# Column scores two groups at a time, the first norm's application on ScalarE, and one chain of small operations for both layer norms

**Profile.** One profiled execution on the slowest core, in us unless ns is written; L12 is line 12 of the kernel. 1 busy time (PEld: TensorE's weight loads), 2 busy tenths in 40 slices (PEclk: granted clock), 3 DMA queues, 4 the chain that ended last, 5 costly groups with the idle time before them and its releaser, 6 DMA issues.

```text
span 213.0 us, 7513 instructions
## 1 busy us (share of the span) xinstructions
PE 177.6 (83%) x2884; PEld 118.6 (56%) x2886; DVE 175.1 (82%) x348; ACT 147.3 (69%) x311; POOL 137.7 (65%) x300
## 2 busy tenths in 40 slices
PE   4899999991998998989998999999977875493680
PEld 1357776760775765667675676677753432133670
DVE  3378898864989999999999889898623699996894
ACT  3357696791576676777777779787747999916940
POOL 7764777871788878888778788766321566510782
PEclk9999999996697899999999999999999999999557
DMA  5466656655225334243646552430000000000255
GB/s 146 86 138 101 102 114 108 139 116 99 61 47 107 82 74 95 61 110 77 118 105 52 119 79 54 88 64 5 5 0 0 3 0 0 0 0 3 74 171 150
DMA packets 48979, 15.71 MB, mean 74 GB/s; under 512 B 35824, under 2 KB 48944, under 8 KB 48944
## 3 DMA queue, kind: packets, MB, share of 16 engines
q1 hardware_dynamic: 48944, 15.23, 34.7%
HBM read 4.74 MB, written 2.10 MB: 32 GB/s over the span
## 4 chain that ended last, share of the span: by engine, by line
POOL 30%; PE 20%; DVE 17%; issue 16%; ACT 12%; DMA 4%; SPq 0%; POOLq 0%; ACTq 0%; another core or an unknown queue 0%; DVEq 0%
POOL v_pad L383 5%; POOL q_parts L418 5%; POOL x L432 4%; PE psum L627 4%; ACT ctx_sb L549 4%; DVE q_norm L848 4%; DVE neg_max L820 4%; POOL rstd L395 4%; PE psum L618 4%; PE psum L655 4%; POOL rstd L406 4%; PE psum L740 3%; POOL k_parts L412 3%; ACT q_parts L503 2%; ACT hi L572 2%
## 5 line engine op out<-in xcount | busy, mean ns | idle before, releaser
L820 DVE TENSOR_REDUCE neg_max<-psum 128x4 bf16<-128x512 f32 x128 | 84.9, 682 | 4.9 <-PE psum L627 4.7
L481 ACT ACTIVATE probs<-psum 128x512 f32<-128x512 f32 x128 | 72.5, 595 | 6.7 <-PE psum L632 6.5
L618 PE MATMUL psum<-ident_b,neg_max 128*128 128x128 bf16 x512 | 51.0, 223 | 6.8 <-DVE neg_max L820 5.0
L627 PE MATMUL psum<-k_stack,q_stack 32*128 32x128 f16 x512 | 50.8, 219 | 0.6 <-DMA q_stack<-q_parts 0.6
L632 PE MATMUL psum<-q_stack,k_stack 32*128 32x128 f16 x512 | 50.8, 219 | 0.0
L618 PEld LDWEIGHTS psum<-ident_b,neg_max 128*128 128x128 bf16 x512 | 31.9, 99 | 22.7 <-DVE neg_max L820 9.7
L503 ACT ACTIVATE q_parts<-q_norm 128x256 f16<-128x256 f32 x32 | 13.3, 416 | 36.8 <-DVE q_norm L848 36.7
L627 PEld LDWEIGHTS psum<-k_stack,q_stack 32*128 32x128 f16 x512 | 28.6, 93 | 15.2 <-issue 2.5
L655 PE MATMUL psum<-probs,v_pad 128*32 128x128 f32 x1024 | 36.3, 285 | 0.0
L655 PEld LDWEIGHTS psum<-probs,v_pad 128*32 128x32 f32 x1024 | 27.2, 113 | 3.8 <-issue 0.6
L418 POOL TENSOR_TENSOR q_parts<-q_norm,q_parts 128x256 f16<-128x256 f32 x32 | 21.6, 675 | 11.8 <-ACT q_parts L503 11.8
(11 more groups left out here) (85 smaller groups left out, 256.6 us busy)
## 6 DMA issues: line engine op xcount, KB each, us to landing
x_sb<-in_x_dram SPq DMA_DIRECT2D x16, 128.0 KB, 2.4
ctx_sb<-in_ctx_dram SPq DMA_DIRECT2D x16, 128.0 KB, 2.6
out_dram<-x SPq DMA_DIRECT2D x8, 256.0 KB, 2.3
k_stack<-k_parts SPq DMA_TRANSPOSE x32, 2.6
q_stack<-q_parts SPq DMA_TRANSPOSE x32, 2.5
w_dn<-in_L_ffn_w_down_dram SPq DMA_DIRECT2D x1, 176.0 KB, 3.4
w_gu<-in_L_ffn_w_gate_dram SPq DMA_DIRECT2D x1, 128.0 KB, 3.0
w_gu<-in_L_ffn_w_up_dram SPq DMA_DIRECT2D x1, 128.0 KB, 3.8
```

Of the source, the lines that this page charges most:

```text
L481: act.activation(probs[:, pb, (g + 1) % NG, :], col_scores[cb % 3], ACT.Exp, scale=SCALE).then_inc(exped, 1)
L618: pe.matmul(bank[:, t * S:(t + 1) * S], neg_max[:, gs, t:t + 1].to_broadcast([P, P]), ident_b[:, :], start=(t == 0), stop=False, skip_grou ...
L627: return pe.matmul(row_scores[(NG * b + g) % 3][:, t * S:(t + 1) * S], q_stack[group, b % STACKS, t, :], k_stack[group, b % STACKS, t, :], ...
L820: dve.tensor_reduce(neg_max[:, g, :], row_scores[(NG * b + g) % 3].rearrange("q (t k) -> q t k", t=NT), AX.X, ALU.max, negate=True).then_i ...
```

**Starting point.**

| | before |
|---|---|
| time, median of 2 runs | 215.13 us (214.79 to 215.47) |
| profiled execution | 214.79 us, span 213.0 us, mean granted clock 0.946 |
| PE busy | 177.6 us (83%) |
| VectorE (DVE) busy | 175.1 us (82%) |
| ScalarE (ACT) busy | 147.3 us (69%) |
| GpSimd (POOL) busy | 137.7 us (65%) |
| chain that ended last | POOL 30%, PE 20%, DVE 17%, issue 16%, ACT 12%, DMA 4% |

**Computes.**

```python
# x, ctx: (32, 128, 128) f32; 16 heads of 8; weights (352, 128) and (128, 352)
x = x + xattn(layernorm(x), ctx, ctx)
#   scores = q k^T / sqrt(8); attn = softmax(scores) @ v, for each of 16 heads
x = x + ffn(layernorm(x), ...)
#   act_fake_quant: scale = sigmoid(clip) * max|x| / 127 over the whole tensor,
#                   clip(round(x / scale), -128, 127) * scale
#   weight_fake_quant: the same with one scale for each row
#   h = act_fake_quant(silu(xq @ wg^T) * (xq @ wu^T)); out = h @ wd^T
```

**Change tried.**

- TensorE: a step has two halves. In each it issues the biases of two groups, then the row and column scores of two groups. All column scores belong to the batch before (so far the last group's were of the batch at hand). Groups are taken in the order 1, 0, 3, 2. Probabilities times V stand behind the first half, for the batch two back, the transposes behind the second half. The weights are turned one step later.
- ScalarE makes q_norm and the coarse part of q, each directly from x, with the reciprocal deviation as scale and the shifted mean as bias; VectorE no longer makes q_norm. The order of its other work in a step changes.
- GpSimd: one chain (variance, negated mean, power, shift) takes the statistics of two batches for the first norm and of two for the second at once. V is padded, and the residual added, later in its step.
- VectorE divides one step later, behind the second row maximum, and takes the second norm's statistics behind the fourth.

```diff
+        def turned_group(n):
+
+            return n + 1 - 2 * (n % 2)
+
...
-        LEAD, LAG = 3, 4
+        LEAD, LAG = 3, 5
         FILL = 8
-        WEIGHTS = 8
+        WEIGHTS = 12
         AHEAD = 2
-        WARM = {-2: (8, 0, 0, 0), -1: (12, 0, 0, 0), 0: (0, 2, 2, 3), 1: (2, 2, 1, 1)}
+        WARM = {-2: (8, 0), -1: (12, 0), 0: (0, 4), 1: (4, 2)}
         SCALE_WARM, QUANT_WARM, SPREAD_WARM = 16, 4, 18
...
+            def normalise(m):
+
+                first = 0 if m < NB // 2 else 2
+                last = 4 if m >= 4 else 2
+                if last > first:
+                    part = slice(first, last)
+                    wait(pool, normed, 2 * m)
+                    wait(pool, stats1, min(m + 1, NB // 2))
+                    wait(pool, stats2, m - 3)
+                    pool.tensor_scalar(var_eps[:, part], bn[:, m % 2, part, 2], 1.0 / D, EPS, ALU.mult,
+                                       ALU.add).then_inc(moments, 1)
+                    pool.tensor_scalar(neg_mean[:, part], bn[:, m % 2, part, 1], -1.0, 0.0, ALU.mult,
+                                       ALU.add).then_inc(moments, 1)
+                    pool.wait_ge(moments, 2 * m + 2)
+                    wait(pool, q_normed, min(2 * (m - 1), NB))
+                    wait(pool, q_hi, min(2 * (m - 1), NB))
+                    wait(pool, y_done, 2 * (m - 5))
+                    pool.tensor_tensor(rstd[:, m % 2, part], var_eps[:, part], minus_half[:, part],
+                                       ALU.pow).then_inc(normed, 1)
+                    pool.wait_ge(normed, 2 * m + 1)
+                    pool.tensor_tensor(shift[:, m % 2, part], neg_mean[:, part], rstd[:, m % 2, part],
+                                       ALU.mult).then_inc(normed, 1)
...
-                if pa == 0 and exists(ja, pa, NB):
-                    pool.wait_ge(stats1, ja + 1)
-                    pool.tensor_scalar(ve1[:, :], bn1[:, ja % 2, 2:6:3], 1.0 / D, EPS, ALU.mult,
-                                       ALU.add).then_inc(var1, 1)
-                    pool.wait_ge(var1, ja + 1)
-                    pool.tensor_tensor(rstd1[:, :], ve1[:, :], minus_half[:, :], ALU.pow).then_inc(rstd1_done, 1)
...
-                jc, pc = later(j, p, -4)
-                if p == 0 and exists(jc, pc, NB):
-                    pool.wait_ge(stats2, jc + 1)
-                    pool.tensor_scalar(ve2[:, :], bn2[:, jc % 2, 2:6:3], 1.0 / D, EPS, ALU.mult,
-                                       ALU.add).then_inc(var2, 1)
-                    pool.tensor_scalar(neg_mean2[:, :], bn2[:, jc % 2, 1:5:3], -1.0, 0.0, ALU.mult,
-                                       ALU.add).then_inc(var2, 1)
-                    pool.wait_ge(var2, 2 * jc + 2)
-                    wait(pool, y_done, 2 * jc)
-                    pool.tensor_tensor(rstd2[:, :], ve2[:, :], minus_half[:, :], ALU.pow).then_inc(rstd2_done, 1)
-                    pool.wait_ge(rstd2_done, 2 * jc + 1)
-                    pool.tensor_tensor(shift2[:, :], neg_mean2[:, :], rstd2[:, :], ALU.mult).then_inc(rstd2_done, 1)
...
+                    pool.wait_ge(q_normed, a + 1)
                     pool.wait_ge(q_hi, a + 1)
...
-                jr, pr = later(j, p, -2)
+                jv, pv = later(j, p, -1)
+                v = number(jv, pv)
+                if exists(jv, pv, NB):
+                    wait_load(pool, ctx_here, jv)
+                    wait(pool, pv_done, v - 1)
+
+                    vp = v_pad[:, pv].rearrange("k (u s) w -> k u s w", s=2)
+                    for s in range(2):
+                        pool.tensor_tensor(
+                            vp[:, :, s, s * DK:(s + 1) * DK],
+                            ctx_sb[:, v, :].rearrange("k (u s d) -> k u s d", s=2, d=DK)[:, :, s, :],
+                            ones_tile[:, 0:D // 2].rearrange("k (u d) -> k u d", d=DK), ALU.mult).then_inc(v_padded, 1)
+
+                jr, pr = later(j, p, -3)
                 r = number(jr, pr)
                 if exists(jr, pr, NB) and not is_batch(jr, pr, NB - 1):
                     pool.wait_ge(attn_done, r + 1)
                     pool.tensor_tensor(x1[:, r, :], x_sb[:, r, :], attn[:, pr, :], ALU.add).then_inc(x1_done, 1)
-
+                if p == 0 and 1 <= j + 2 < NB // 2 + 4:
+                    normalise(j + 2)
+
+            normalise(0)
...
-                def exponential(g):
-
-                    jb, pb = later(j, p, 0 if g >= 3 else -1)
-                    cb = NG * number(jb, pb) + (g + 1) % NG
-                    if exists(jb, pb, NB):
-                        act.wait_ge(col_scored, cb + 1)
-                        wait(act, pv_done, number(jb, pb) - 1)
-                        act.activation(probs[:, pb, (g + 1) % NG, :], col_scores[cb % 3], ACT.Exp,
+                def exponential(n):
+                    s = NG * (b - 1) + n
+                    c = turned_group(s)
+                    if 1 <= b <= NB:
+                        act.wait_ge(col_scored, s + 1)
+                        wait(act, pv_done, c // NG - 1)
+                        act.activation(probs[:, c // NG % 2, c % NG, :], col_scores[s % 3], ACT.Exp,
                                        scale=SCALE).then_inc(exped, 1)
                 jo, po = later(j, p, -2)
                 o = number(jo, po)
-                exponential(0)
-                if exists(jo, po, NB):
-                    act.wait_ge(pv_done, o + 1)
-                    wait(act, r_turned, o)
-                    act.activation(o_sb[:, :, :].rearrange("r n q -> r (n q)"), o_ps[po], ACT.Copy).then_inc(o_copied, 1)
-                if exists(ja, pa, NB):
+                def coarse_k():
                     wait_load(act, ctx_here, ja)
                     wait_stack(act, k_stacked, a - PBUF)
                     act.activation(
                         k_parts[:, a % PBUF].rearrange("t h (m n) d -> t h m n d", n=2)[:, :, :, 0, :],
                         ctx_sb[:, a, :].rearrange("t (h d) -> t h d", d=DK).unsqueeze(2).to_broadcast([P, NH, 2, DK]),
                         ACT.Copy).then_inc(k_hi, 1)
+                if b < 0 and exists(ja, pa, NB):
+                    coarse_k()
+                exponential(0)
                 exponential(1)
-                exponential(2)
                 if exists(ja, pa, NB):
-                    act.wait_ge(q_normed, a + 1)
+                    wait_load(act, x_in, ja)
+                    act.wait_ge(normed, 2 * (ja + 1))
+                    wait(act, q_lo, a - 1)
+                    act.activation(q_norm[:, pa, :], x_sb[:, a, :], ACT.Identity, scale=rstd[:, ja % 2, pa:pa + 1],
+                                   bias=shift[:, ja % 2, pa:pa + 1]).then_inc(q_normed, 1)
                     wait_stack(act, q_stacked, a - PBUF)
                     act.activation(
                         q_parts[:, a % PBUF, :, 0:2, :],
-                        q_norm[:, pa, :].rearrange("t (h d) -> t h d", d=DK).unsqueeze(2).to_broadcast([P, NH, 2, DK]),
-                        ACT.Copy).then_inc(q_hi, 1)
-                exponential(3)
-                je, pe_ = later(j, p, -4)
-                e = number(je, pe_)
-                if exists(je, pe_, NB):
-
-                    act.wait_ge(rstd2_done, 2 * je + 2)
-                    act.activation(y[:, e, :], x1[:, e, :], ACT.Identity, scale=rstd2[:, pe_:pe_ + 1],
-                                   bias=shift2[:, pe_:pe_ + 1]).then_inc(y_done, 1)
-                if is_batch(j, p, NB):
+                        x_sb[:, a, :].rearrange("t (h d) -> t h d", d=DK).unsqueeze(2).to_broadcast([P, NH, 2, DK]),
+                        ACT.Identity, scale=rstd[:, ja % 2, pa:pa + 1],
+                        bias=shift[:, ja % 2, pa:pa + 1]).then_inc(q_hi, 1)
+                if exists(jo, po, NB):
+                    act.wait_ge(pv_done, o + 1)
+                    wait(act, r_turned, o)
+                    act.activation(o_sb[:, :, :].rearrange("r n q -> r (n q)"), o_ps[po], ACT.Copy).then_inc(o_copied, 1)
+                if is_batch(j, p, NB + 1):
                     act.wait_ge(w_turned, 1)
                     act.activation(gu_wT[:, :, :, :], w_turn[:, :, :, :], ACT.Copy).then_inc(w_ready, 1)
@@ -521,6 +526,17 @@
                     act.activation(dn_wT[0:CH[-1], NCH - 1, :], d_turn[0:CH[-1], NCH - 1, :], ACT.Copy).then_inc(
                         w_ready, 1)
                     act.activation(dn_row[:, :], d_row, ACT.Copy).then_inc(w_ready, 1)
+                if b >= 0 and exists(ja, pa, NB):
+                    coarse_k()
+                exponential(2)
+                exponential(3)
+                je, pe_ = later(j, p, -5)
+                e = number(je, pe_)
+                if exists(je, pe_, NB):
+
+                    act.wait_ge(normed, 2 * (je + 5))
+                    act.activation(y[:, e, :], x1[:, e, :], ACT.Identity, scale=rstd[:, je % 2, 2 + pe_:3 + pe_],
+                                   bias=shift[:, je % 2, 2 + pe_:3 + pe_]).then_inc(y_done, 1)
```

(157 more changed lines are left out.)

**Predicted.** VectorE was taken to bound the attention stage; a period of 3.75 instead of 4.0 us saves 8 us over some 30 batches, and later work returns 1.5: 215.1 - 8 + 1.5 = 208.6 us, range 203 to 215.

**Outcome.** Change in run time: +13.8%.

| | before | after |
|---|---|---|
| time, median | 215.49 us (10 runs) | 245.37 us (11 runs, 242.97 to 246.52) |
| ratio | | 1.138 (95% interval 1.134 to 1.143) |
| span of the profiled execution, granted clock | 213.0 us, 0.946 | 241.2 us, 0.879 |
| first to last start of a row maximum | 9.6 to 150.4 us | 10.5 to 180.1 us |
| last row maximum to the end of the span | 62.6 us | 61.1 us |

Times are medians of all runs, while ratios compare only runs in the faster of two states that executions fall into, which leaves out 220.38 and 224.57 us of the ten before.

The account below looks back on a forecast made before the run.

Parts of the forecast that it names:

- GpSimd stays below the others: In the attention stage, GpSimd runs one chain for two batches in place of two and stays below the other engines.
- The sum: 215.1 - 8 + 1.5 = 208.6 us: attention period 4.0 to near 3.75 over some 30 batches, plus later exponentials and drain.
- The way to the other side: ScalarE stands 1 us every second step, q_norm awaiting second-norm statistics and GpSimd's chain: 217 us; slower, chance 0.11.
- The clock as the path of the loss: In the slower case, PE goes idle and its clock falls, as to 0.50 before; several such stretches bring 217 us.
- ScalarE's share, 3.5 us a batch: In the attention stage, ScalarE takes over q_norm, near 0.37 us in throughput: 3.15 becomes 3.5 us a batch.
- VectorE set the pace, and freeing it pays: VectorE, busy 29.10 of 30 us in attention, loses q_norm's 485 ns a batch: about 3.9 becomes 3.4 us.
- TensorE changes half as often, 0.35 us a batch: In attention, four fewer changes between bias and score matmuls, 0.09 us each, take PE from 3.75 to 3.4 us.

**Why the prediction was wrong.**

**What was measured, and its main cause.** The changed kernel took 245.4 us against 215.5 before, ratio 1.138 (1.134 to 1.143), where 208.6 us was forecast. The cause is one wait that the merging of the two norms' chains of small operations made: the first norm's scale and shift, which ScalarE needs for q_norm, now wait for statistics of an x1 that GpSimd writes in the same step, and so the chain stands behind all other work of that step. Through it runs a ring: ScalarE's coarse K, GpSimd's remainders of K and Q (k_lo, q_lo), padded V and x1, VectorE's statistics, GpSimd's chain, ScalarE's q_norm, and ScalarE's order from there to the coarse K of the next even step. It takes 10.45 us for two batches in the trace, from one k_lo of an even step to the next, where the kernel before takes 8.2 to 9.1 us between the same operations (92 to 135 us), and it leaves every engine idle in turn. An estimate from the shortest pairs, 10.5 against 8.3 us, gives 2.2 us for each of some 15 pairs, 33 us; the attention stage grew by 28.8 us. With the wait put on statistics a pair older, and one four-wide chain still serving both norms, the kernel took 209.35 us, 36 us less; with the chains taken apart it took 210.38 us. Both moved the first norm's chain to the head of GpSimd's step as well, so they show what the wait and the place behind it cost together, and not each alone.

**The failed step: "GpSimd stays below the others".** This is true of its busy time, 132.7 us or 55% of the span, but the forecast concluded from it that the merged chain costs nothing. The sum compared the work of four engines and took a period a little above the greatest; ScalarE's wait for the chain's end stands in it at nothing. What the runs showed in its place is that ScalarE stood for up to 2.4 us ahead of q_norm in nearly every second step, 25.7 us over the kernel, until the chain's end released it. The test is the power alone: as a multiplication it took 0.20 us in place of 1.02, 13.8 us over the kernel, and the time fell by 16.3 us, to 229.11 us.

**The way to the other side.** The prediction named this very wait, priced at 1 us of standing in every second step, and gave 217 us and a chance of 0.11. The wait was the right one; its size and its chance were not, and the prediction took it for a wait that lowers the clock, and not for a ring that sets the period. The stretch from GpSimd's first operation of the step to the end of its chain could be summed from rows of before: k_lo and q_lo 0.67 each, V 0.6, x1 0.45, statistics 0.43, and a chain of over 1.3 with a power of at least 0.70, 4.1 us or more; in the trace it was 4.8 us (112.31 to 117.11), with a power of 1.02. In that time ScalarE had 2.6 us of work that it may do (four exponentials and y), so it stands for the rest, 2.3 us. For 16 pairs 2.3 us would be 37; the trace has 25.7 us ahead of q_norm in 14 waits of 0.5 to 2.4 us.

**The clock as the path of the loss.** The prediction let TensorE's idle time lower its clock and put part of the loss there. The mean granted clock did fall, from 0.946 to 0.879, but the cycle of 10.45 us stands in a stretch, 105 to 125 us, where it was 1.00. The ring is there without the lower clock:

```profile
105.00:115.00 10.00, 8.03 (x192) 6.29 (x188) 7.60 (x20) 8.78 (x20) 5.98 (x13) 1.00 0.39 80
115.00:125.00 10.00, 6.95 (x153) 5.21 (x148) 7.18 (x17) 7.62 (x18) 6.11 (x14) 1.00 0.37 75
```

In other stretches the clock goes with longer pairs: by every second k_lo from 36.3 us on, those in which it was 0.72 to 0.86 took 10.95 to 12.56 us, 11 us more in all than at 10.5 each. But the kernel before has such pairs too, three from 40.9 to 73.3 us at 0.81 to 0.87, with 7.5 us more than at 8.3 each. By this estimate some 4 us of the loss lie in such pairs, and not all of that need be the clock's. The Trainium skill, page "TensorE: Matmul & The Clock Gate", section "Wait — 56ns, not 53.3ns?", has matmuls of 128 columns 55.8 ns apart at the high clock and 107 ns at the low one; the trace agrees, with six steps from one row score to the next in 0.34 us at a granted clock of 1.00 (104.31 to 104.65 us) and in 0.65 us at 0.50 (101.88 to 102.53 us).

**ScalarE's share, 3.5 us a batch.** Too small. With the wait moved out of the way, ScalarE's step is 3.93 us from q_norm to q_norm (99.99 to 103.92 us) without a gap, and every second step there takes 4.4 to 4.5 us:

```profile
99.99 0.48 ACT L508 ACTIVATE q_norm<-x_sb,shift,rstd 128x128 f32<-128x128 f32 x1
...
103.92 0.49 ACT L508 ACTIVATE q_norm<-x_sb,shift,rstd 128x128 f32<-128x128 f32 x1
...
108.41 0.48 ACT L508 ACTIVATE q_norm<-x_sb,shift,rstd 128x128 f32<-128x128 f32 x1
```

The prediction priced the new q_norm (482 ns forecast, 492 measured) and let the coarse Q cost what it did, but that operation, so far a plain copy, now takes scale and bias from tiles and 590 ns in place of 416; both together put 21.2 us on ScalarE (147.3 to 168.5). The Trainium skill, page "ScalarE: Activation LUTs", section "What ACT_TABLE_LOAD costs", has about 93 ns for each per-partition pointer operand. Two of them would make 186 ns, an estimate by that rule, and the trace, with 174, agrees.

**VectorE set the pace, and freeing it pays.** The first half held for the kernel before: 29.10 of 30 us busy. The second shows only where the ring is gone. There, giving q_norm back to VectorE cost 10 us (219.32 against 209.35), yet VectorE was then busy for 26.08 of 30 us and not full; what returned was ScalarE's wait for VectorE's q_norm, 25.4 us over the kernel. So, as much as the traces show, the move to ScalarE pays by taking out a handoff between two engines, and not by VectorE's busy time; only one place for q_norm on VectorE was tried.

**TensorE changes half as often, 0.35 us a batch.** This is borne out as work and not as time. With the same matmuls, TensorE was busy for 177.6 us before and for 167.6 or 167.7 us in each of the three kernels that work in halves without the ring (chains apart, older pair, q_norm back on VectorE), about 0.3 us less a batch, at granted clocks of 0.946 and 0.953 to 0.958. But with q_norm on VectorE, where the halves and the single chain were what was left of the change, the kernel was 2.2% slower than before (interval 1.6 to 2.8). The halves alone were not tried.

**The sum.** Its 208.6 us is nearly the 209.35 us that the kernel takes with the wait on an older pair. That is in part luck: its ScalarE term was 0.4 us a batch too low, and its start was too low as well. The 4.0 us a batch came from thirty row maxima in 30 us, of which two had begun ahead of the window; 28 start in it, which is 4.3 us a batch, and by GpSimd's k_lo two batches take 8.2 to 9.1 us there. The same error stands in all its terms that divide a busy time by 7.5. The kernel on an older pair takes 4.2 us a batch (8.3 to 8.4 us for two, 89 to 131 us) and not 3.75. And 4.0 less 3.75 is 0.25 us a batch, not 0.28, 7.5 us and not 8.

**What to carry to other kernels.**

Before small operations of two stages are merged into one, write down for each result who waits for it and what the merged operation waits for: the merged one waits for the later of its inputs, and hands that wait to the more urgent of its readers. Sum the ring that this closes, through every engine's own order, and set it beside the busiest engine: the period can't be shorter than either, and an engine at 55% can pass each microsecond of its work on to the end, as the power did here. If the merging is wanted, feed it an older set of the less urgent input and put it at the head of the step: here the two together gave 36 us back and kept the merged chain.

**What the hardware showed that was not expected.**

- GpSimd's power grows with the number of columns: 0.70 us for 128x2 and 1.02 us for 128x4, 0.16 us a column between these two sizes, while a multiplication of 128x2 or 128x4 takes 0.195 and 0.20 us. Two two-wide powers of 0.70 against one of 1.02 save 0.38 us; over the kernel the powers took 17.8 us in place of 22.5, nearly all of the 5.0 us by which GpSimd's busy time fell (137.7 to 132.7).
- An activation of 128x256 elements takes 416 ns as a copy from q_norm and 590 ns with scale and bias taken from tiles (by the other activation function, Identity in place of Copy).
